# Two graph layers over 10,000 nodes: 78 full contraction steps, and the 16 left columns of four row blocks as four row tiles of TensorE

### What is the reference?

```python
def layernorm(x): m = mean(x); return (x - m) / sqrt(var(x) + 1e-5)
# x: 10000 x 128, adj: 10000 x 10000 float32 (mostly zero), item: 10000 x 128
# layer 1
h  = item @ W_item.T + b_item
x1 = layernorm(x + relu(adj @ h + x @ W_user.T + b_user))
# layer 2: attention over the same graph
Wh = x1 @ W
e  = leaky_relu(Wh @ a[:128] + (Wh @ a[128:]).T, 0.2)
att = softmax(where(adj > 0, e, -9e15), axis=1)
out = layernorm(x1 + elu(att @ Wh))
```

### What does the change do?

There are now 78 full steps of four windows that don't overlap (9,984 columns), and 16 columns are left. Four row blocks form a group, five groups in all. The 16 left columns of the four blocks of a group are loaded into the four slices of 32 partitions, transposed in one instruction, and contracted by four matmuls of 16 rows x 512 columns at four row positions of TensorE, into the accumulators of the four blocks. Layer 1 has four accumulators in a ring for this; layer 2 uses its four banks. In layer 2 ScalarE copies the row factors of the four blocks into the four slices, and one vector instruction makes the group's weights. The masks of the left columns stay in SBUF as bytes. Some banks and small tiles have moved to make room.

```diff
-    STEPS = -(-N // P)
+    STEPS = N // P
+    LEFT = N - STEPS * P
+    TILES = STEPS + 1
-    BASE = [0, WIN, 2 * WIN, N - WIN]
+    BASE = [a * WIN for a in range(A)]
+    GROUPS = (NB + 1) // A
...
-        acc1 = (banks[5], banks[0])
+        acc1 = (banks[5], banks[0], banks[1], banks[2])
...
 # gpsimd queue: the left columns of four blocks
+            def load_left(g):
+                pool.wait_ge(left_cleared, 2)
+                if not is_first(g):
+                    pool.wait_ge(left_turned, g)
+                for a in range(A):
...
+                        src = adj[bass.ds((A * g + a) * IB, IB), N - LEFT:N].rearrange("(g i) w -> i g w", i=Q)
+                        pool.dma_start(raw_left[a * Q:(a + 1) * Q, :, 0:LEFT], src).then_inc(left_loaded, 16)
...
 # TensorE, layer 1
+            def left_products(k, g):
+                pe.wait_ge(left_turned, g + 1)
+                if not is_first(k):
+                    pe.wait_ge(relu_done, k)
+                for a in range(A):
+                    live = TAIL if a == A - 1 and isinstance(g, int) and g == GROUPS - 1 else IB
+                    rows = slice(a * Q, a * Q + LEFT)
+                    mm = nc.tensor.matmul(acc1[a][:, 0:live], h[rows, STEPS, :], left_t[rows, 0:live],
+                                          start=a > 0, stop=False, tile_position=(a * Q, 0))
+                mm.then_inc(left_contracted, 1)
...
+                    if a == 0 and c == (NC - 1 if first else 4):
+                        left_products(k, g)
...
-                        mm = nc.tensor.matmul(acc1[par][:, 0:live], h[:, c * SPC + s, :],
+                        mm = nc.tensor.matmul(acc1[a][:, 0:live], h[:, c * SPC + s, :],
                                               adj_t[:, c % 2, s * width:s * width + live],
-                                              start=(c == 0 and s == 0), stop=(c == NC - 1 and s == LS - 1))
+                                              start=(a == 0 and c == 0 and s == 0), stop=(c == NC - 1 and s == LS - 1))
...
 # TensorE, layer 2
+            def left_products2(g):
+                pe.wait_ge(right_ready, RGROUPS)
+                pe.wait_ge(left_weights_made, g + 1)
+                for a in range(A):
+                    live = TAIL if a == A - 1 and isinstance(g, int) and g == GROUPS - 1 else IB
+                    rows = slice(a * Q, a * Q + LEFT)
+                    nc.tensor.matmul(acc2[a // 2][a % 2][:, 0:live], awh[rows, STEPS, :], prob_left[rows, 0:live],
+                                     start=a >= 2, stop=False, tile_position=(a * Q, 0))
...
+                    if par == 0 and b == STEPS - 1:
+                        left_products2(g)
...
 # vector engine
+            def left_transposed(k, g):
+                dve.wait_ge(left_loaded, 64 * (g + 1) + (16 if isinstance(g, int) and g == GROUPS - 1 else 0))
+                if not is_first(k):
+                    dve.wait_ge(left_contracted, g)
+                    dve.wait_ge(left_masked, g)
+                nc.vector.transpose(left_t, raw_left.rearrange("p g w -> p (g w)")).then_inc(left_turned, 1)
...
+                    if c == NC - 2 and par == 0:
+                        dve.wait_ge(left_f_copied, A * (g + 1))
+                        if not first:
+                            dve.wait_ge(step_contracted, k * STEPS)
+                        nc.vector.scalar_tensor_tensor(out=prob_left, in0=f_left, scalar=c_col[:, STEPS:TILES],
+                                                       in1=left_mask[:, g * IB:(g + 1) * IB] if isinstance(g, int) else left_mask[:, bass.ds(g * IB, IB)],
+                                                       op0=ALU.max, op1=ALU.mult).then_inc(left_weights_made, 1)
...
 # ScalarE, layer 1 and layer 2
+            def left_mask_made(g):
+                act.wait_ge(left_turned, g + 1)
...
+                nc.scalar.activation(mine, left_t, ACT.Sign).then_inc(left_masked, 1)
...
+                if par == 0:
+                    act.wait_ge(f_ready, 2 * g + 2)
...
+                    for a in range(A):
+                        rows, lo = slice(a * Q, (a + 1) * Q), g * 2 * SB + a * IB
+                        mine = f_row[rows, lo:lo + IB] if isinstance(g, int) else f_row[rows, bass.ds(lo, IB)]
+                        nc.scalar.copy(f_left[rows, :], mine).then_inc(left_f_copied, 1)
```

More of the change, by code:

```diff
@@ L119, in resnorm_two_graph_layers @@
         w_in = sb("w_in", [P, 3, D])
+        a_col, ab_col, c_col = (w_in[:, :, :].rearrange("p n d -> p (n d)")[:, i * TILES:(i + 1) * TILES] for i in range(3))
+        t_cols = drop_last[:, 0:3 * Q]
         w_t = sb("w_t", [P, 3, D])
@@ L330, in load_items @@
                 eng.dma_start(home, rows).then_inc(item_loaded[group], 16)
+            if n < SPC:
+                eng.wait_ge(left_cleared, 1)
+                for a in quarters:
+                    eng.dma_start(h[a * Q:a * Q + LEFT, STEPS, :], item[N - LEFT:N, :]).then_inc(item_loaded[group], 16)
         def load_x(eng, k, width, quarters):
@@ L359, in _, with block_loads @@
                 load_adjacency(sp, 0, u, IB, (0, 1))
-            def block_loads(k, par, width, first):
+            def block_loads(k, a, width, first, g):
                 for u in range(UPB):
@@ L420, in _, with layer2 @@
                 sp.wait_ge(masks_stored[half], 16 * (NB + 1))
-            def layer2(k, par, width, first):
+            def layer2(k, par, width, first, g):
                 if not (isinstance(k, int) and k >= NK - 1):
@@ L460, in _, with small_loads @@
                                     pattern=[[1, P]], channel_multiplier=1).then_inc(constants_made, 1)
[L461 to L476, removed]
+            def load_left(g):
[3 more added lines that the diff above has]
+                for a in range(A):
+                    if a == A - 1 and isinstance(g, int) and g == GROUPS - 1:
+                        full = TAIL // Q
+                        src = adj[NB * IB:NB * IB + full * Q, N - LEFT:N].rearrange("(g i) w -> i g w", i=Q)
+                        pool.dma_start(raw_left[a * Q:(a + 1) * Q, 0:full, 0:LEFT], src).then_inc(left_loaded, 16)
+                        rest = TAIL - full * Q
+                        pool.dma_start(raw_left[a * Q:a * Q + rest, full, 0:LEFT], adj[N - rest:N, N - LEFT:N]).then_inc(left_loaded, 16)
+                    else:
+                        src = adj[bass.ds((A * g + a) * IB, IB), N - LEFT:N].rearrange("(g i) w -> i g w", i=Q)
+                        pool.dma_start(raw_left[a * Q:(a + 1) * Q, :, 0:LEFT], src).then_inc(left_loaded, 16)
+            def small_loads(k, a, width, first, g):
+                if first:
+                    pool.wait_ge(half_turned, 2)
+                else:
+                    load_x(pool, k, width, range(A))
+                if a == 0:
+                    load_left(g)
+            blocks(pool, small_loads)
         @block.tensor
@@ L488, in item_transposes @@
                 order = ident.rearrange("p (a g j) -> p g a j", a=A, j=Q // SPC) if steps_of(c) == SPC else ident
-                for s in range(steps_of(c)):
+                for s in range(tiles_of_h(c)):
                     to = item_banks[c % 2][s // 4][:, (s % 4) * P:(s % 4 + 1) * P]
@@ L569, in scores_back, with contract @@
                 nc.tensor.transpose(ps_tst[0:2 * TPB, 0:P], ts_col[:, :, :].rearrange("p o t -> p (o t)"), ident).then_inc(scores_turned, 1)
-            def contract(k, par, width, first):
+            def left_products(k, g):
+                pe.wait_ge(left_turned, g + 1)
+                if not is_first(k):
+                    pe.wait_ge(relu_done, k)
+                for a in range(A):
+                    live = TAIL if a == A - 1 and isinstance(g, int) and g == GROUPS - 1 else IB
[3 more added lines that the diff above has]
+                mm.then_inc(left_contracted, 1)
+            def contract(k, a, width, first, g):
                 live = width if width == IB else TAIL
@@ L627, in layer2 @@
                     now = prob_of(k, b)
-                    left = nc.tensor.matmul(acc2[par][0][:, 0:IB], awh[:, b, :], now[:, 0:IB], start=b == 0, stop=b == STEPS - 1)
+                    begins = par == 0 and b == 0
+                    if par == 0 and b == STEPS - 1:
+                        left_products2(g)
+                    left = nc.tensor.matmul(acc2[par][0][:, 0:IB], awh[:, b, :], now[:, 0:IB], start=begins, stop=b == STEPS - 1)
                     if isinstance(k, int) and k == NK - 1 and b >= SPLIT:
@@ L792, in _, with transposes @@
                 last.then_inc(h_ready, 1)
-            def transposes(k, par, width, first):
+            def left_transposed(k, g):
[4 more added lines that the diff above has]
+                nc.vector.transpose(left_t, raw_left.rearrange("p g w -> p (g w)")).then_inc(left_turned, 1)
+            def transposes(k, a, width, first, g):
                 for c in range(NC):
@@ L821, in transposes @@
```

(15 more changed lines are left out.)

157 lines of the change are left out of this document (80 added, 77 removed).

### What does the profiler show before the change?

How to read it: one execution, slowest core, us unless ns; L and a number is a source line. 1 busy time by engine, 2 the same in 40 slices (tenths; PEclk the granted TensorE clock), 3 DMA queues, 4 the chain that set the end, 5 groups by cost and what they waited for, 6 DMA issues and landing times.

```text
span 2764.1 us, 22872 instructions
## 1 busy us (share of the span) xinstructions
PE 2748.6 (99%) x7043; PEld 1283.4 (46%) x7043; DVE 2419.4 (88%) x2563; ACT 892.2 (32%) x674; POOL 54.4 (2%) x113
## 2 busy tenths in 40 slices
PE   9999999999999999999999999999999999999998
PEld 6444444444444444444554444444444444444455
DVE  6888888888888888888899898989898989898988
ACT  5555555555555555555541000001010101010101
POOL 0000000000000000000000000000000000000000
PEclk9999999999999999999999999999999999999999
DMA  9999999999999999999880000000000101010000
GB/s 307 356 315 311 309 319 311 314 315 311 318 313 315 314 312 316 315 314 317 254 217 1 19 18 17 21 14 25 10 28 6 31 3 34 0 34 0 16 0 21
DMA packets 292907, 468.13 MB, mean 169 GB/s; under 512 B 17339, under 2 KB 124974, under 8 KB 292718
## 3 DMA queue, kind: packets, MB, share of 16 engines
q1 hardware_dynamic: 156062, 233.88, 28.3%
q10 hardware_dynamic: 134224, 228.67, 26.0%
q0 software_dynamic: 2560, 4.86, 0.6%
HBM read 443.79 MB, written 23.55 MB: 169 GB/s over the span
## 4 chain that ended last, share of the span: by engine, by line
PE 97%; DVE 2%; ACT 0%; DMA 0%; issue 0%; ACTq 0%; SPq 0%; DVEq 0%
PE bank L587 48%; PE bank L628 24%; PE bank L633 23%; PE bank L561 1%; PE bank L585 1%; PE bank L616 1%; DVE adj_t L951 0%; DVE adj_t L684 0%; PE bank L500 0%; PE bank L656 0%; DVE area_h L846 0%; DMA area_h<-in_L_gnn_item_feat_dram 0%; ACT area_p L1058 0%; PE bank L491 0%; ACTq L314 0%
## 5 line engine op out<-in xcount | busy, mean ns | idle before, releaser
L587 PE MATMUL bank<-adj_t,area_h 128*128 128x512 f32 (+1 forms) x3160 | 1334.3, 582 | 0.7 <-DVE adj_t L684 0.7
L951 DVE SCALAR_TENSOR_TENSOR adj_t<-area_r,c_col,area_h 128x1024 f32<-128x1024 uint8 (+2 forms) x782 | 948.7, 1257 | 117.2 <-PE bank L633 115.9
L684 DVE STREAM_TRANSPOSE adj_t<-area_r 128x2048 f32<-128x2048 f32 (+3 forms) x400 | 893.0, 2233 | 172.4 <-PE bank L587 104.5
L587 PEld LDWEIGHTS bank<-adj_t,area_h 128*128 128x128 f32 x3160 | 597.0, 190 | 713.0 <-issue 705.8
L1068 ACT ACTIVATE mask_out<-adj_t 128x4096 uint8<-128x4096 f32 (+1 forms) x200 | 700.1, 3501 | 643.3 <-DVE packing L762 362.3
L628 PE MATMUL bank<-adj_t,area_r 128*128 128x512 f32 x1564 | 797.9, 592 | 1.2 <-DVE adj_t L951 1.2
L633 PE MATMUL bank<-adj_t,area_r 128*128 128x512 f32 (+1 forms) x1548 | 765.3, 576 | 0.0
L633 PEld LDWEIGHTS bank<-adj_t,area_r 128*128 128x128 f32 x1548 | 294.1, 190 | 370.2 <-issue 370.2
L628 PEld LDWEIGHTS bank<-adj_t,area_r 128*128 128x128 f32 x1564 | 296.1, 190 | 346.3 <-issue 326.7
L846 DVE TENSOR_TENSOR area_h<-area_p,bit_of 128x2048 uint32<-128x2048 uint32 (+4 forms) x101 | 220.9, 2188 | 0.0
L1195 ACT ACTIVATE area_h<-bank,empty_sums 128x512 f32<-128x512 f32 x9 | 6.2, 687 | 431.2 <-PE bank L633 431.2
(11 more groups left out here) (143 smaller groups left out, 494.1 us busy)
## 6 DMA issues: line engine op xcount, KB each, us to landing
area_r<-in_adj_dram SPq DMA_DIRECT2D x312, 512.0 KB, 9.6
area_r<-in_adj_dram ACTq DMA_DIRECT2D x312, 512.0 KB, 10.0
area_r<-in_adj_dram SPq DMA_DIRECT2D x78, 480.0 KB, 8.7
area_r<-in_adj_dram ACTq DMA_DIRECT2D x78, 480.0 KB, 8.9
mask_scratch<-packed ACTq DMA_DIRECT2D x40, 320.0 KB, 7.8
area_p<-mask_scratch SPq DMA_DIRECT2D x20, 640.0 KB, 6.1
x_scratch<-area_s ACTq DMA_DIRECT2D x20, 256.0 KB, 5.7
area_h<-x_scratch SPq DMA_DIRECT2D x10, 512.0 KB, 3.9
```

Source lines behind the costliest of these rows:

```text
L587: mm = nc.tensor.matmul(acc1[par][:, 0:live], h[:, c * SPC + s, :], adj_t[:, c % 2, s * width:s * width + live], start=(c == 0 and s == 0) ...
L684: nc.vector.transpose(dst, src).then_inc(half_turned, 1)
L951: nc.vector.scalar_tensor_tensor(out=prob_of(k, b)[:, 0:width], in0=lhs, scalar=c_col[:, b:b + 1], in1=unpacked[:, c % 2, n, 0:width // 4] ...
```

### How long did it take before?

| | |
|---|---|
| time, median of 3 runs | 2768.39 us (2765.13 to 2770.02) |
| the profiled execution: time, span | 2765.76 us, 2764.1 us |
| TensorE matmul busy | 2748.6 us, 99% |
| vector engine busy | 2419.4 us, 88% |
| ScalarE busy | 892.2 us, 32% |
| chain that ended last: TensorE, vector engine | 97%, 2% |
| TensorE, layer 1 steps (L587) | 3160 records, 1334.3 us |
| TensorE, layer 2 steps (L628 and L633) | 3112 records, 1563.2 us summed |

### Did it help?

Run time went down by 0.59%.

| | before | changed |
|---|---|---|
| median of 4 runs | 2768.43 us (2765.13 to 2770.02) | 2751.28 us (2748.66 to 2753.64) |
| ratio, 95% interval | | 0.9941 (0.9928 to 0.9954) |
| span of the profiled execution | 2764.1 us | 2752.0 us |

The change is faster by 17.2 us. The forecast was 20.4 us, with a range of 8 to 28.

What follows compares the result with a forecast made beforehand. TensorE was taken to bound the kernel in both layers. From 2768.4 us, 33.5 us saved by the steps, 11 us added for the groups and 2 us for the block borders gave 2748 us, range 2740 to 2760.

Steps and rivals of the forecast that it cites:

- What the steps give: TensorE, both layers: one step of 79 fewer for 19 full row blocks and the 272-column tail, 33.5 us saved.
- What the groups cost: TensorE, five groups of four overlapping row-tiled matmuls per layer: an estimated 1.1 us each, 11 us for ten.
- The way to a slower kernel that the forecast named, tiles in sequence: TensorE tiles run in sequence (34 us back), each border stalls 0.5 us (10 us more): 2779 us; slower given 0.05.
- The border of the blocks: Vector engine at block borders: last chunk 0.86 us shorter, 1 us slack nearly gone; 0.1 us per block, 2 us.
- the vector engine's new work: Extra transposes, masks and weights, like the small loads, were claimed hidden behind TensorE; no time was added for them.

### Why was the prediction right, and how its terms fared?

The kernel became faster by 17.2 us (2768.43 to 2751.28, ratio 0.9941, interval 0.9928 to 0.9954), for a forecast of 20.4 us and a range of 8 to 28. The main cause is the one argued: TensorE sets the end in both layers, a step of 512 columns costs it 0.858 us, and the change does without one of 79 steps in each of 20 row blocks of both layers (33.5 us by the measured time of a step), while the 16 left columns of four blocks cost one short group of overlapping row tiles. These groups cost 12.6 us. With all work on the left columns taken out, the kernel took 2738.6 us, 12.7 us less.

**What the steps give: right.** The forecast was 33.5 us. A super-block of layer 2 without a group fell from 137.40 to 135.68 us, just two steps; in layer 1, once two later repairs had taken the waits at the block borders away (the vector engine's loop written out, and its packing moved), every block fell from 69.67 to 68.81 us, just one.

**What the groups cost: right in kind, a little low.** The forecast was 1.1 us a group: four 256-column tiles at the start of the kernel took 0.32 of their estimated serial time, and the same share was taken for 512 columns. It is 1.26 us: 1.07 us for the group, which is 0.31 of the serial time and as forecast, and 0.19 us on the steps behind it, which had no term. That makes 12.6 us in all for 11. That the share came out so near is in part luck: with 32 columns for 512 the group still cost 0.55 us, 0.35 us of it by itself, so its price isn't proportional to the columns, as the share took it to be. With the four tiles set two steps apart, each cost 1.24 us by itself, a group 5.0 us, and the kernel took 2787.8 us, 0.7% slower than before. Four tiles together cost what one costs; this overlap decides the sign of the change. The way to a slower kernel that the forecast named, tiles in sequence, was the right one to fear; it had it at 2779 us.

**The border of the blocks: right in kind.** The last chunk of a block has six steps instead of seven, and that uses up the vector engine's slack of 1 us. Forecast was 0.1 us per block, 2 us in all; measured were 0.05 to 0.13 us, 1.2 us in all. A kernel in which, with other repairs, the packing stood behind the second half transpose had none of it.

**What the forecast lacked: the loop.** It took the vector engine's new work off the chain as hidden, and looked at what each engine does, not at the shape of its program. The four accumulators made the loop's body four blocks long instead of two. The vector engine's jump back to the loop's head went from 0.4 us to 5.3 us, at a border where 4.3 us of it could be hidden, and TensorE lost the rest at each of the two jumps: 1.9 us in all in the first trace, 2.3 us in the second. The loss stayed when all loads of the left columns were taken out, didn't clearly grow when they were doubled, and was gone when the vector engine's loop was written out. That the jump waits for code is inferred, not shown. The first suspicion, those small loads, was wrong.

**The sum.** 33.5 - 12.6 - 1.2 - 2.3 = 17.4 us saved; the two timings of the changed kernel gave 17.2 and 17.9 us. The forecast of 20.4 us was 3 us too high: 1.6 us for the groups and 2.3 us for the loop, less 0.8 us that it allowed too much for the borders. The first trace of each kernel differ by only 12.1 us. There the sum is 33.5 - 12.6 - 1.2 - 1.9 = 17.8 us, less a start 3.1 us later and 2.5 us lost between the layers, and these two belong to no term. The kernel before loses time at its start as well: filler matmuls there gained it 3.3 us. TensorE's idle time between the layers was 2.67 us in one execution and 0.37 us in another of the same kernel. Open is why the first item rows land anywhere from 5.6 to 6.6 us, what else moves the start of layer 1 (39.4 to 42.6 us without more filler), and whether the place of the mask load ever matters.

With the loop written out, the filler at the start, the packing moved and a mask load put later, all on top of the change, the kernel took 2745.3 us, 0.84% less than before the change (interval 0.7 to 1.0%), and 5.3 us less than the change alone on the same chip.

### What carries over to other kernels?

A remainder of the contraction that fills an eighth of a step can be gathered over several output blocks and run as row tiles to different banks: issued back to back, four cost here what one costs; apart, they ate the gain. Price such a group from one of its own size, and count the delay on the steps behind it. When a change lengthens a loop's body, look at the time from the branch to the first instruction of the loop's head on each engine, and set it against that engine's slack at this point. And before small terms are read from a difference of two traces, find out how much of it the same kernel shows from one execution to the next.

### What did the runs show of the hardware?

- Four matmuls of 16 rows x 512 columns at four row positions to four banks took 1.07 us; one alone took 1.05 us. Each way the steps behind took 0.19 us more. Four of 16 x 32 took 0.35 us, and 0.2 us on the steps behind. An ordinary step of 512 columns is 0.86 us. The Trainium skill ("TensorEngine Tiling (Array Packing)", "Key Properties") states that tiles run independently and that a change of the tiling mode drains TensorE; the rows agree with the first, and the 0.19 us behind a group and the 0.19 us behind a single tile go with the second, though no row names a drain.
- A jump to the head of a loop took the vector engine 0.4 us over a body of two blocks, and 4.9 to 5.8 us over one of four, in 16 jumps of eight traces. TensorE, SyncE and GpSimd jumped over their own programs for the same four blocks in 0.3 us, ScalarE in 6.2 to 7.6 us.
- At the start TensorE ran at half rate (0.246 us for a record of 128 columns, 0.136 at full rate) somewhere between 5 and 19 us in all eight traces of the changed kernel and its variants with six filler matmuls, and was at full rate from 7 or 8 us until layer 1 in both traces of the kernel before; before the first two sets of item transposes it stood idle for up to 2.5 us in some of the former and up to 1.8 us in the latter. With fifteen filler matmuls it was at full rate from the first set on in all three traces. The kernel before gained 3.3 us from them, and its spread was 2.7 us for 4.1.
